# A transformer block with three attentions: loops written out four groups at a time, values issued two key tiles together, chosen scores side by side

**Profiler page.** One profiled execution on the slowest core, in us unless ns is written; L12 is line 12 of the kernel. 1 busy time (PEld: TensorE's weight loads), 2 busy tenths in 40 slices (PEclk: granted clock), 3 DMA queues, 4 the chain that ended last, 5 costly groups with the idle time before them and its releaser, 6 DMA issues. The chain is left out here.

```text
span 3672.8 us, 62275 instructions
## 1 busy us (share of the span) xinstructions
PE 3017.1 (82%) x20067; PEld 1654.1 (45%) x20067; DVE 1725.5 (47%) x3482; ACT 1343.8 (37%) x2762; POOL 842.1 (23%) x684
## 2 busy tenths in 40 slices
PE   4797153389999999999999999999999999474992
PEld 4575133134444444444444444444444444263772
DVE  4454563144545545454454544444545445334444
ACT  1443230134444444444444444444444344202441
POOL 4001310322304213032131231421304213003004
PEclk9998575589999999999999999999999999775996
DMA  3433522133142231431313313133142231453333
GB/s 145 171 111 112 175 86 59 54 105 92 41 113 73 66 99 33 113 85 53 100 40 105 94 49 104 61 87 94 39 112 76 63 99 33 130 189 136 112 114 103
DMA packets 166440, 342.20 MB, mean 93 GB/s; under 512 B 39447, under 2 KB 104825, under 8 KB 159511
## 3 DMA queue, kind: packets, MB, share of 16 engines
q1 hardware_dynamic: 151292, 306.71, 27.7%
q0 software_dynamic: 8960, 27.23, 2.1%
q10 hardware_dynamic: 5915, 4.59, 0.4%
HBM read 183.75 MB, written 65.11 MB: 68 GB/s over the span
## 5 line engine op out<-in xcount | busy, mean ns | idle before, releaser
L1546 DVE TENSOR_REDUCE a_parts<-a_psM 128x1 f32<-128x512 f32 (+3 forms) x1560 | 822.4, 554 | 777.4 <-PE a_psM L1784 607.8
L1711 ACT ACTIVATE a_prob<-a_psS 128x512 f32<-128x512 f32 (+3 forms) x1536 | 737.0, 490 | 1034.8 <-PE a_psS L1799 776.3
L1808 PE MATMUL a_psO<-a_prob,a_V 128*64 128x512 f32 (+3 forms) x3072 | 626.2, 502 | 0.0
L1795 PE MATMUL a_psS<-a_Q,a_K 99*128 99x512 f16 (+3 forms) x768 | 255.8, 333 | 57.7 <-issue 46.3
L1781 PE MATMUL a_psM<-a_K,a_Q 96*128 96x512 f16 (+3 forms) x780 | 255.8, 335 | 45.4 <-DVE a_parts L1546 28.3
L1291 POOL TENSOR_TENSOR a_o_val<-a_o_val,a_o_inv 128x1024 f32<-128x1024 f32 x48 | 111.6, 2353 | 702.6 <-DMA a_o_inv<-s_inverses 702.6
L1808 PEld LDWEIGHTS a_psO<-a_prob,a_V 128*64 128x64 f32 x3072 | 183.1, 135 | 173.8 <-issue 122.2
L1795 PE MATMUL a_psS<-a_Q,a_KW 99*128 99x512 f16 (+3 forms) x768 | 258.1, 336 | 0.1
L1796 PE MATMUL a_psS<-a_Q,a_KW 96*128 96x512 f16 (+3 forms) x768 | 256.1, 333 | 0.0
L1796 PE MATMUL a_psS<-a_Q,a_K 96*128 96x512 f16 (+3 forms) x768 | 255.8, 333 | 0.0
L1781 PE MATMUL a_psM<-a_KW,a_Q 96*128 96x512 f16 (+3 forms) x780 | 249.7, 334 | 6.7 <-DVE a_parts L1546 6.2
(11 more groups left out here) (313 smaller groups left out, 4781.0 us busy)
## 6 DMA issues: line engine op xcount, KB each, us to landing
a_Q<-a_Qs SPq DMA_DIRECT2D x204, 128.0 KB, 2.8
a_KW<-a_Ws SPq DMA_DIRECT2D x204, 128.0 KB, 2.6
a_o_inv<-s_inverses SPq DMA_DIRECT2D x51, 512.0 KB
1w<-in_L_ffn_W SPq DMA_DIRECT2D x18, 1024.0 KB, 8.8
a_W<-s_wsplit SPq DMA_DIRECT2D x18, 1024.0 KB, 5.1
a_XB<-s_xt SPq DMA_DIRECT2D x18, 1024.0 KB, 7.7
2w<-in_L_ffn_W SPq DMA_DIRECT2D x18, 1024.0 KB, 8.8
a_K<-s_kr SPq DMA_DIRECT2D x68, 256.0 KB, 3.8
```

Of the source, the lines that this page charges most:

```text
L1546: ins = dve.tensor_reduce(parts[:, k, c, i:i + 1], psM[:, before % 2, 0:w], AX, ALU.max)
L1711: act.activation(prob[:, pair % 2, k, at:end], tile, ACT.Exp, scale=EXP_SCALE).then_inc(exp_done, 1)
L1795: pe.matmul(out, keys[:, j, 0, tile], Q[:, j, 0, cols], start=True, stop=False)
L1808: last = pe.matmul(psO[64 * k:64 * k + 64, a:(c + 1) * BANK], V[:, k, j, p, :], prob[:, (j * GT + p) % 2, k, a:(c + 1) * BANK], start=(p = ...
```

**Timings so far.**

| what | before |
|---|---|
| median of 3 runs | 3675.89 us |
| profiled execution, its own time | 3674.43 us |
| its span | 3672.8 us |
| busy over the span: TensorE, VectorE, ScalarE, GpSimd | 82%, 47%, 37%, 23% |
| TensorE busy from 1400 to 1600 us, inside the attention | 190.60 of 200 us |
| TensorE busy from 2400 to 2800 us | 379.43 of 400 us, clock 0.98 |
| TensorE idle before the first score matmul of a group, 1400 to 3200 us, put down to issue | 33.8 us in 11 waits, longest 3.4 |
| granted TensorE clock, 1965 to 1967 us (start of a group) | 0.54 |
| a 128x512 float32 values matmul (L1808), mean of 1128 | 601 ns |
| a weight load of a chosen score matmul (L1796), median | 112 ns |

**Task.**

```python
def _attn(q, k, v, causal):
    scale = 1.0 / math.sqrt(q.shape[-1])                 # 96 wide: 32 plain, 64 rotated
    s = jnp.einsum('bhqd,bhkd->bhqk', q, k) * scale
    if causal: ...
    return jnp.einsum('bhqk,bhkd->bhqd', jax.nn.softmax(s, axis=-1), v)   # values 32 wide

_, idx = jax.lax.top_k(scores, KEEP)                     # KEEP = 64 tokens of each sequence
sel = jnp.take_along_axis(x, jnp.sort(idx, axis=1)[:, :, None], axis=1)
a1 = _attn(q, k1, v1, causal=True)      # latent keys
a2 = _attn(q, ks, vs, causal=False)     # the 64 chosen keys (ks, vs from sel)
a3 = _attn(q, kw, vw, causal=True)      # window keys
out = g[:, 0] * a1 + g[:, 1] * a2 + g[:, 2] * a3
```

**Modification.** The loops of GpSimd, VectorE, ScalarE and TensorE run 4 turns of 4 groups written out instead of 16 turns of one. PV steps come in pairs, after the scores of tiles 2, 4, 6 and 7, with three probability buffers instead of two. The chosen keys are scored in one step: the two halves of the queries go to the lower and the upper 64 partitions of one bank, with one exponential for both; their values are one matmul against a block-diagonal VC of 128 columns. For this, the chosen values are projected twice, once for each 64 partitions. The chosen output of the last head moves from the end of the group into its last head, and that head's chosen scores come after tile 4. `mix` shares memory with `o_inv[:, 2]`, and VectorE waits for its store before it inverts.

```diff
+PV_AFTER = {2: (0, 1), 4: (2, 3), 6: (4, 5), 7: (6, 7)}
+PROBS = 3
+def chosen_at(j):
+    return 4 if j == HG - 1 else GT - 1
 def main_steps(j):
...
-        if p:
-            steps.append((("PV", j, p - 1), 4 * (T - (p - 1) * P)))
-    for c in range(HB):
-        steps.append((("S", j, CHOSEN_KEYS, 0, c), 3 * BANK))
-    steps.append((("PV", j, GT - 1), 4 * P))
+        if p == chosen_at(j):
+            steps.append((("S", j, CHOSEN_KEYS, 0, 0), 3 * BANK))
+        for v in PV_AFTER.get(p, ()):
+            steps.append((("PV", j, v), 4 * (T - v * P)))
     steps.append((("OUT", j), 0))
...
+    fill += [(HG - 1 + CHOSEN_LAST_AT, ("G", "chosen_o", HG - 1))]
...
-    plan.append(("G", "chosen_o", HG - 1))
...
-            with pe.Fori(0, B * G) as n:
+            with pe.Fori(0, B) as batch_:
+                for n in (batch_ * G + g for g in range(G)):
...
+            def chosen_scores(j, u):
+                outs = [psS[64 * c:64 * c + KEEP, u % RING, :] for c in range(HB)]
+                cols = [slice(c * BANK, (c + 1) * BANK) for c in range(HB)]
+                for c in range(HB):
+                    pe.matmul(outs[c], KC[:, j, 0, :], Q[:, j, 0, cols[c]], start=True, stop=False)
+                for c in range(HB):
+                    pe.matmul(outs[c], KC[0:D, j, 0, :], Q[0:D, j, 1, cols[c]], start=False, stop=False)
+                for c in range(HB):
+                    last = pe.matmul(outs[c], KC[0:D, j, 1, :], Q[0:D, j, 0, cols[c]], start=False, stop=True)
+                return last
...
-                        for c in range(HB):
-                            last = pe.matmul(psG[64 * c:64 * c + 64, :], VC[:, j, :], prob_c[:, c * BANK:(c + 1) * BANK],
-                                             start=True, stop=True)
-                        last.then_inc(g_mm, 1)
+                            pe.matmul(psG[:, :], VC[:, j, :], prob_c[:, :], start=True, stop=True).then_inc(g_mm, 1)
...
-                    last = three(psG[0:KEEP, 0:P], [[SB[:, c, l, :] for l in range(HL)] for c in range(CK)],
-                                 [[w_selv[:, l, c, :] for l in range(HL)] for c in range(CK)])
+                    for half in range(HB):
+                        last = three(psG[64 * half:64 * half + KEEP, 0:P], [[SB[:, c, l, :] for l in range(HL)] for c in range(CK)],
+                                     [[w_selv[:, l, c, :] for l in range(HL)] for c in range(CK)])
...
+                                if k == LATENT_KEYS and c == (p * P) // BANK:
+                                    act.wait_ge(pv_mm, n * NPV + (j * GT + max(p - PROBS + 1, 0)))
```

More of the change, by code:

```diff
@@ L1093 @@
 JOBS_SPAN = (0.16, 2.72)
-CHOSEN_OUT_AT = 0.09
+CHOSEN_OUT_AT, CHOSEN_LAST_AT = 0.09, 0.84
 SR = 3 * HG * GT
+VALUE_COPIES = 2
+PV_AFTER = {2: (0, 1), 4: (2, 3), 6: (4, 5), 7: (6, 7)}
+PROBS = 3
+def chosen_at(j):
+    return 4 if j == HG - 1 else GT - 1
 def main_steps(j):
@@ L1221, in attention @@
         Cs = sb("Cs", [P, 3, HL, KEEP], F16)
-        Vs, CVs = sb("Vs", [P, 2, GT, P]), sb("CVs", [KEEP, P])
+        Vs, CVs = sb("Vs", [P, 2, GT, P]), sb("CVs", [P, P])
         parts4 = sb("parts4", [P, 2, 4, BANK])
@@ L1226, in attention @@
         KC = sb("KC", [K99, HG, HL, KEEP], F16)
-        V, VC = sb("V", [P, 2, HG, GT, 2 * DV]), sb("VC", [P, HG, 2 * DV])
+        V, VC = sb("V", [P, 2, HG, GT, 2 * DV]), sb("VC", [P, HG, P])
         maxima, parts = sb("maxima", [P, 3 * GT]), sb("parts", [P, 2, HB, GT])
         max_rows = sb("max_rows", [3 * GT, P], F16)
-        prob = sb("prob", [P, 2, 2, T])
-        prob_c = sb("prob_c", [P, T])
+        prob = [sb(f"prob{q}", [P, 2, T - q * P]) for q in range(PROBS)]
+        prob_c = sb("prob_c", [P, BANK])
         o_raw, oc_raw = sb("o_raw", [P, T]), sb("oc_raw", [P, BANK])
         o_val, o_inv = sb("o_val", [P, 3, T]), sb("o_inv", [P, 3, T])
+        mix = o_inv[:, 2, :].bitcast(F16).rearrange("p (l t) -> p l t", l=HL)
         sums = sb("sums", [SR, P])
-        mix, zero = sb("mix", [P, HL, T], F16), sb("zero", [P, 1])
+        zero, half = sb("zero", [P, 1]), sb("half", [P, HB])
         psS, psO = pb("psS", [P, RING, BANK]), pb("psO", [P, T])
@@ L1265, in attention, with prob_of, last_unit @@
         row_jobs = [n + 1 for n, x in enumerate(jobs) if x[0] == "MAXROW"]
+        def prob_of(p):
+            return prob[p % PROBS]
+        def last_unit(j):
+            return max(unit_of[(j, CHOSEN_KEYS, 0, 0)], unit_of[(j, WINDOW_KEYS, GT - 1, HB - 1)])
         def chosen_o_job(j):
@@ L1403, in scored @@
                 def scored(j):
-                    sp.wait_ge(s_mm, sp.snap(here * NU + (unit_of[(j, CHOSEN_KEYS, 0, HB - 1)] + 1)))
+                    sp.wait_ge(s_mm, sp.snap(here * NU + (last_unit(j) + 1)))
                 for j in range(2):
@@ L1419, in _ @@
                 move_chosen(chosen_ready(2), 2)
+                move_chosen(chosen_ready(3), 3)
+                move_out(here, 3)
                 scored(3)
                 repack(3, next_batch)
-                move_out(here, 3)
-                move_chosen(chosen_ready(3), 3)
             sp.dma_start(gates[:, :], s["gates"][B - 1, 0:HG * GT, :].rearrange("p g -> g p").unsqueeze(2), allow_slow_non_contiguous=True).then_inc(gates_in, 16)
@@ L1437, in _ @@
             ones.one(pool.memset(V[:, :, :, :, :].rearrange("p k j i d -> p (k j i) d")[:, :, DV:2 * DV], 1.0))
-            ones.one(pool.memset(VC[0:KEEP, :, DV:2 * DV], 1.0))
-            ones.one(pool.memset(VC[KEEP:P, :, :], 0.0))
-            ones.one(pool.memset(prob_c[KEEP:P, :], 0.0))
+            ones.one(pool.memset(VC[:, :, :], 0.0))
+            ones.one(pool.memset(half[:, :], 0.0))
+            for c in range(HB):
+                ones.one(pool.memset(half[64 * c:64 * c + KEEP, c:c + 1], 1.0))
+                ones.one(pool.memset(VC[64 * c:64 * c + KEEP, :, 64 * c + DV:64 * c + 2 * DV], 1.0))
             pool.wait_ge(const_in, CONSTS)
-            pool.wait_ge(ones_set, 4)
+            pool.wait_ge(ones_set, 7)
             zeros = Steps(pool, set_)
@@ L1468, in copy_values @@
                 cols = slice(j * DV, (j + 1) * DV)
-                pool.tensor_tensor(VC[0:KEEP, j, 0:DV], CVs[:, cols], zero[0:KEEP, :].broadcast_to([KEEP, DV]), ALU.add).then_inc(v_copied, 1)
+                pool.tensor_tensor(VC[:, j, :].rearrange("p (c x) -> p c x", c=HB)[:, :, 0:DV],
+                                   CVs[:, cols].unsqueeze(1).broadcast_to([P, HB, DV]), bcast(half[:, :], DV), ALU.mult).then_inc(v_copied, 1)
                 pool.tensor_copy(V[:, :, j, :, 0:DV], Vs[:, :, :, cols]).then_inc(v_copied, 1)
@@ L1483, in _ @@
                 copy_values(j)
[L1484 to L1500, removed]
+            with pool.Fori(0, B) as batch_:
+                for n in (batch_ * G + g for g in range(G)):
+                    d = r = t = 0
+                    for x in plan:
+                        d += x[0] == "G" and by_dve(x)
+                        if x[0] == "ROPE":
+                            rope(n * NR + (NR + r), x[1], x[2], n * ND + (FD + d))
+                            r += 1
+                        if x[0] == "JOIN":
+                            join(n * NR + (NR + t), x[1], x[2])
+                            t += 1
+                        if x[0] == "MIX":
+                            mix_group(pool, n)
+                        if x[0:2] == ("G", "chosen_o"):
+                            pool.wait_ge(g_act, n * NA + (FA + chosen_o_act(x[2])))
+                            pool.wait_ge(pv_mm, n * NPV + (x[2] + 1) * GT)
+                            copy_values(x[2])
         @block.vector
@@ L1558, in invert @@
                 dve.wait_ge(gates_in, n * 16 + 16)
+                dve.wait_ge(mix_stored, n * 16)
                 steps = Steps(dve, inverted, n)
@@ L1581, in _ @@
                     merge(done)
[L1582 to L1610, removed]
@@ new lines, in _ @@
+            with dve.Fori(0, B) as batch_:
+                for n in (batch_ * G + g for g in range(G)):
+                    done = q = a = heads = 0
+                    for x in plan:
+                        if x[0] in ("G", "MAXROW"):
+                            q += 1
+                            a += by_act(x)
+                        if x[:2] in SPLIT_JOBS:
+                            if x[1] == "chosen_k":
+                                dve.wait_ge(roped, n * NR + (NR + ropes_before("chosen", 0)))
+                            split_job(x, n * NA + (FA + a))
+                        if x[:2] == ("G", "turn"):
+                            turn_job(x, n * NJ + (FJ + q), n * NR + (NR + ropes_before(x[2], x[3])))
+                        if x[0] == "OUT":
+                            j = x[1]
+                            dve.wait_ge(pv_mm, n * NPV + (j + 1) * GT)
+                            dve.wait_ge(o_moved, n * (64 * HG) + 64 * j)
+                            dve.tensor_copy(o_raw[:, :], psO[:, :]).then_inc(o_out, 1)
+                        if x[0] == "INVERT":
```

(147 more changed lines are left out.)

**Estimate beforehand.** TensorE was taken to bound the attention, busy 190.60 of 200 us. Gains of 56 + 36 + 25 less 14 gave 103 us, so about 3573 us, range 3530 to 3618 us.

**After the run.** Faster: a run takes 2.6% less time than it did.

The kernel after the change takes 3578.99 us (3577.17 to 3582.78, 4 runs), against 3675.05 us for the kernel before on the same chip. The ratio is 0.9742, with a 95% interval of 0.9725 to 0.9759: 96 us less. The forecast was 3573 us.

The account below looks back on a forecast made before the run.

Parts of the forecast that it names:

- the two large terms: In TensorE's attention: 12 fewer loop turn ends, about 56 us back; chosen score matmuls overlapping on two 64-partition halves, counted as 36 us.
- The third: TensorE's changes between scores and values: pairing values steps makes 2 to 3 fewer per head, 0.18 us each, about 25 us.
- the allowance for what goes against the change: On TensorE: about 6 us for projecting chosen values twice, 8 us for more waits on VectorE's maxima and late exponentials.
- The way to lose: Four-fold code stalls at issue within a turn, once per head: nearly 300 us added, some 3870 us; slower given chance 0.05.
- the first: End of TensorE's loop turn: 3.1 us idle plus 1.6 us from half clock, 12 times, about 56 us back.

**Why the prediction was right, and where its terms were not.**

The time, 3579 us, lies 6 us from the forecast of 3573 us, and the two large terms were right in mechanism and close in size. The third was not, and the allowance for what goes against the change came out right only in its sum.

**The main cause: 12 fewer turn ends, about 60 us of the 96.** The forecast took 3.1 us of idle TensorE and 1.6 us of half-clock work at each end of a loop turn, times 12, 56 us. With all four loops put back to one group per turn the kernel took 3641.76 us, 60 us above the change. With TensorE's loop alone put back it took 3641.39 us, 63 us above. The traces of before and after give the same: per group, idle time put down to issue fell from 3.07 to 0.98 us, and the time lost to the lowered clock (what the granted clock lacks to full, times the length) from 2.5 to 0.8 us, together 60 us over 16 groups. The 1.6 us were read at one turn end with a granted clock of 0.79 over the 8 us behind it. At 6 of the 15 turn ends before it was 0.60 to 0.69, and the mean loss is 2.1 us.

What TensorE does in the gap is in part in the trace before: the branch at the end of its loop body takes 3.5 to 4.1 us each time it jumps back, and 83 ns the one time it does not. The Trainium skill, page "Advanced Engine Details and Errata", section "Control Flow Timing", puts a compare-and-branch at about 108 ns; the branch that leaves the loop is near that, the 15 that jump back over some 1900 matmuls and weight loads take over thirty times as long, and here the measurement decides. In each of these 15 one packet of 16 KB moves on an instruction queue. It starts 1.0 to 1.25 us after the branch and ends 1.3 to 1.5 us before the branch does, and where it takes longer the branch does too. That points to the fetch of the code at the loop's start, but what the packet holds the trace does not say, and no run changed it.

**Written-out code is fetched smoothly.** The way to lose was a stall at issue inside the longer body, up to 300 us. It did not come: TensorE's only idle time ahead of scores that is put down to issue, from 1343 to 1919 us, is the 3.9 us of the one turn end, and one instruction queue moved 2.46 MB instead of 2.85, the other 0.85 instead of 0.81.

**Chosen scores on two column halves at once: 37 us, forecast 36.** The same six matmuls made full-width, with everything else kept (which leaves out the scores of the chosen keys), ran one after the other, 0.22 us apart, and the kernel took 3619.74 us, 37 us above the change. In the traces the six of a head took 1.30 us before and 0.70 after, 38 us for 64 heads. The forecast reached this from the values matmuls, which already overlapped in the trace before: 42 us. It then took off 6 because two weight loads of 112 ns just fit under one matmul of 0.22 us, as if they ran one after the other. In the trace after they start within 0.01 us of each other, so that reason was not there, and the run's uncertainty of 10 us could not tell 36 from 42.

**Fewer changes between scores and values: forecast 25 us, measured 7 for three of the four pairs.** This is the step that failed. The forecast had 2 to 3 fewer float32 blocks (runs of values matmuls with nothing between them) per head at 0.18 us each. The count was near: 38 blocks per group before and 30 after, 2 per head. But the pairing did not bring them all: with tiles 0 to 5 singly again there are 33. Putting them singly cost only 7 us (3586.45 us, hardly outside the noise), by its trace nearly all of it in waits, about half of them for VectorE. The plan puts maxima matmuls between the two steps of most pairs. The price of 0.18 us per block is not borne out either. Without waits and without the time lost to the lowered clock a group takes TensorE 137.5 us with the pairs and 137.4 with three of the four taken apart, where three more blocks should have cost 0.54. The pair of the last two tiles was not undone alone, but the traces bound the whole term: this work fell from 140.6 us per group before to 137.5 after, 49 us over 16 groups, and without the 38 of the chosen scores and the 2 that the second projection added some 12 us are left for everything else, at most 0.1 us for each of the 8 blocks.

**What went against it: 14 us forecast, and about 13 by the traces, but not from the parts that were forecast.** Waits for VectorE's maxima rose from 9.0 to 13.9 us in four groups, 1.2 us per group or 20 us in all, where 8 were allowed for these and for exponentials together. They fall little without the pairs (to 12.2), so most of them come from elsewhere, perhaps the moved chosen steps of the last head and the maxima that close up around them; that was not tried alone. On the other side the wait of 0.5 us per group for ScalarE before the last chosen output is gone, about 8 us, which the forecast left out. The second projection of the chosen values added 0.14 us per group, 2 us and not 6; it too goes to the other column half, beside the first.

By the traces the attention is 98 us shorter: 60 from the turn ends and 49 from less work at full clock, less 11 of longer waits. The sum of the single losses, 60 + 37 + 7, is 104 us, and the change brought 96; with 8 to 10 us of uncertainty on each this difference says nothing. That the total came so near owes something to errors of opposite sign: the third term was too high by 13 us or more, the first too low by 4, and the wait that went away was not in the forecast.

**What to carry to other kernels.**

A loop on an engine that bounds the kernel costs several microseconds per turn here, gap and half clock together, so count turns, not only instructions. Write the loop out on all engines at once: with TensorE's loop alone left at short turns the kernel lost 63 us, with the other three left at them 43, of the 60 that all four together are worth. Before counting on steps of the same kind standing side by side, print the plan with its fill: what is put next to each other in one list can be parted by the next.

**What the runs showed that was not expected.**

- The costs of turn ends do not add. TensorE's loop alone put back to one group per turn cost 63 us, the other three 43 us, all four 60 us. Engines that end their turns together hide each other's gap. With only the other three put back ScalarE's own gap was 4.87 us, and three score banks carried TensorE over only part of it: 1.6 to 2.2 us were left.
- The order of the program does not decide whether two matmuls on different column halves overlap. With the three chosen score matmuls of the lower half issued first, the upper half's first still started with the lower half's first, ahead of the lower half's second, and the time did not change (3575.59 us). The Trainium skill, page "TensorE: Matmul & The Clock Gate", section "The mechanism", says that matmuls keep the program's order in start and end and are never reordered; the starts of this run do not keep it, and the measurement decides.
- A gap of 2.8 to 3.9 us on TensorE is followed by half clock for some microseconds, but by varying lengths: 0.59 to 0.79 granted over the 8 us from the first score matmul on.
- The branch of TensorE's attention loop is recorded with nearly the whole gap: 3.3 to 4.1 us when it jumps back, 83 ns when it does not. The other loops of the same kernel jump back on TensorE in 0.21 to 0.24 us.
